# Network bias and scale rows padded to 128 partitions, and nine filler products

## The edit

The bias rows and the two scale rows become tiles of 128 partitions, of which partitions 1 to 127 are set to zero by three memsets; the rows are loaded and written in partition 0, and the load waits for the memsets. The bias products contract over 128 partitions instead of 1. The scale product still reads partition 0 alone. Three filler products (each 128x128 by 128x128, fp32) come ahead of it and six behind it, ahead of the spread product.

```diff
-        row_sb = fb("row_sb", [1, R_END])
+        row_sb = fb("row_sb", [P, R_END])
-        n_scale = [fb(f"n_scale{l}", [1, LAGS]) for l in range(2)]
+        n_scale = [fb(f"n_scale{l}", [P, LAGS]) for l in range(2)]
...
+            sp.wait_ge(zeroed, 3)
+            sp.dma_start(row_sb[0:1], rows).then_inc(rows_in, 16)
...
-                    mm = pe.matmul(MS[0][0:HALF, q:q + 1], n_scale[0][:, HALF * q:HALF * q + HALF], ones[0:1, 0:1],
+                    mm = pe.matmul(MS[0][0:HALF, q:q + 1], n_scale[0][0:1, HALF * q:HALF * q + HALF], ones[0:1, 0:1],
                                    start=True, stop=True)
...
             centred(1)
+            keep_busy(3)
             net_last_scale()
+            keep_busy(6)
             spread_rstd(0)
             keep_busy(3, 4, ident)
...
             dve.memset(eps_col[:], LN_EPS).then_inc(eps_done, 1)
+            dve.memset(row_sb[:, R_BL:R_BR], 0.0).then_inc(zeroed, 1)
+            for l in range(2):
+                dve.memset(n_scale[l][:], 0.0).then_inc(zeroed, 1)
             dve.wait_ge(iota_done, 2)
...
+                if l < 2:
+                    dve.wait_ge(zeroed, 3)
                 if l == 0:
-                    ins = dve.tensor_scalar(n_scale[0][:, half_of(h)], n_rms[:, half_of(h)], 1e-8, None, ALU.add)
+                    ins = dve.tensor_scalar(n_scale[0][0:1, half_of(h)], n_rms[:, half_of(h)], 1e-8, None, ALU.add)
```

More of the change, by code:

```diff
@@ L200, in build @@
         consts, picked, iota_done, idx_done = sem("consts"), sem("picked"), sem("iota_done"), sem("idx_done")
-        eps_done, busy_done = sem("eps_done"), sem("busy_done")
+        eps_done, busy_done, zeroed = sem("eps_done"), sem("busy_done"), sem("zeroed")
         z_done, tau_done, coef_steps = sem("z_done"), sem("tau_done"), sem("coef_steps")
@@ L271, in _ @@
             sp.dma_start(xt[0][:], x[:, 0:NB, :]).then_inc(x_in[0], 16)
-            sp.dma_start(row_sb[:], rows).then_inc(rows_in, 16)
+            sp.wait_ge(zeroed, 3)
+            sp.dma_start(row_sb[0:1], rows).then_inc(rows_in, 16)
             for t in range(1, T):
@@ L402, in _ @@
             pool.wait_ge(spec_done, 1)
-            pool.tensor_tensor(spec[0:1, 0], spec[0:1, 0], row_sb[:, R_BR:R_BR + CH], ALU.add).then_inc(spec_bias, 1)
+            pool.tensor_tensor(spec[0:1, 0], spec[0:1, 0], row_sb[0:1, R_BR:R_BR + CH], ALU.add).then_inc(spec_bias, 1)
             pool.wait_ge(g_mm, 2)
@@ L1097, in net_scale_row @@
                 dve.wait_ge(net_rms, 2 * l + h + 1)
+                if l < 2:
+                    dve.wait_ge(zeroed, 3)
                 if l == 0:
-                    ins = dve.tensor_scalar(n_scale[0][:, half_of(h)], n_rms[:, half_of(h)], 1e-8, None, ALU.add)
+                    ins = dve.tensor_scalar(n_scale[0][0:1, half_of(h)], n_rms[:, half_of(h)], 1e-8, None, ALU.add)
                 else:
                     dve.wait_ge(net_scale, 2 * l + h - 1)
-                    ins = dve.scalar_tensor_tensor(n_scale[l % 2][:, half_of(h)], n_scale[(l - 1) % 2][:, half_of(h)],
+                    ins = dve.scalar_tensor_tensor(n_scale[l % 2][0:1, half_of(h)], n_scale[(l - 1) % 2][0:1, half_of(h)],
                                                    1e-8, n_rms[:, half_of(h)], ALU.mult, ALU.add)
```

## What the kernel has to compute

```
h = tok(x)                               # causal decay filter, 32 x 248 x 128
def rpe_net(idx, Wp, bp, Wl, bl, Wr, br):
    h = idx @ Wp.T + bp                  # one number per lag -> 128 features
    for i in range(3):
        h = relu(srms(h)) @ Wl[i].T + bl[i]
    return relu(srms(h)) @ Wr.T + br
h = h + attn(layernorm(h))               # u * irfft(rfft(v) * rfft(rpe_net)) @ Wo
h = h + ffn(layernorm(h))                # 8 experts, top 2
```

## Where the time went without the edit

| what | us |
|---|---|
| time, median of 3 (lowest, highest) | 183.74 (183.59, 183.79) |
| profiled execution: time, span of the slowest core (core 1) | 183.75, 182.0 |
| spans of cores 0, 2, 3, 6 | 174.5, 174.8, 174.3, 174.7 |
| spans of cores 4, 5, 7 | 171.6, 171.9, 171.7 |
| busy on core 1: TensorE, VectorE, ScalarE, GpSimd | 173.1, 131.9, 125.7, 77.7 |
| mean granted clock, core 1; core 6; core 4 | 0.997; 0.968; 0.979 |
| first memset of VectorE (128x128) | starts 0.91, takes 0.17 |
| VectorE idle before the copy of the lag indices at 1.57 | 0.49 |

### Profiler output for the unedited kernel

One profiled execution on the slowest core, in us unless ns is written; L12 is line 12 of the kernel. 1 busy time (PEld: TensorE's weight loads), 2 busy tenths in 40 slices (PEclk: granted clock), 3 DMA queues, 4 the chain that ended last, 5 costly groups with the idle time before them and its releaser, 6 DMA issues.

```text
span 182.0 us, 2540 instructions; the slowest of 8 cores (171.6 to 182.0 us)
## 1 busy us (share of the span) xinstructions
PE 173.1 (95%) x800; PEld 137.4 (75%) x800; DVE 131.9 (72%) x264; ACT 125.7 (69%) x226; POOL 77.7 (43%) x74
## 2 busy tenths in 40 slices
PE   6999999999999698999999999989999999999981
PEld 6433576989899566989888687858888888888871
DVE  6869344468999999857559475596888667667693
ACT  3442343479999873758688487868788888888850
POOL 7309024004576767653008718443312233331293
PEclk9999999999999999999999999999999999999998
DMA  4999720002990438977172000000001850000001
GB/s 72 283 290 270 173 86 3 0 0 42 250 272 4 61 63 140 282 151 115 44 295 113 4 0 0 2 0 0 4 0 29 244 235 0 4 2 0 0 0 56
DMA packets 4703, 16.31 MB, mean 90 GB/s; under 512 B 605, under 2 KB 1117, under 8 KB 4434
## 3 DMA queue, kind: packets, MB, share of 16 engines
q1 hardware_dynamic: 3538, 11.54, 20.9%
q0 software_dynamic: 1152, 4.62, 13.7%
HBM read 15.62 MB, written 0.54 MB: 89 GB/s over the span
## 4 chain that ended last, share of the span: by engine, by line
PE 78%; DVE 12%; issue 3%; POOL 3%; ACT 2%; DVEq 0%; POOLq 0%; ACTq 0%
PE ps L756 7%; PE ps L760 7%; PE ps L757 7%; PE ps L805 7%; PE ps L779 7%; PE ps L778 7%; PE ps L476 3%; PE ps L482 2%; PE ps L489 2%; PE ps L519 2%; PE ps L452 2%; PE ps L625 2%; PE ps L546 2%; PE ps L454 2%; PE ps L453 2%
## 5 line engine op out<-in xcount | busy, mean ns | idle before, releaser
L1430 DVE TENSOR_TENSOR hid_lo<-hid,hid_hi 128x496 fp32r<-128x496 f32 x63 | 47.1, 749 | 25.1 <-ACT hid_hi L1035 24.6
L1029 ACT ACTIVATE hid<-ps,start_sb 128x496 f32<-128x496 f32 x64 | 43.2, 676 | 18.1 <-PE ps L760 16.0
L434 POOL TENSOR_TENSOR h<-h,scaled 128x496 f32<-128x496 f32 x15 | 25.7, 1716 | 57.7 <-DVE scaled L1388 57.7
L1035 ACT ACTIVATE hid_hi<-hid 128x496 fp32r<-128x496 f32 x63 | 38.4, 609 | 0.0
L756 PE MATMUL ps<-hl,w_hi 128*128 128x496 f32 x64 | 26.3, 410 | 0.0
L778 PE MATMUL ps<-hid_hi,w_hi 128*128 128x496 f32 (+1 forms) x68 | 25.5, 375 | 0.0
L779 PE MATMUL ps<-hid_hi,w_lo 128*128 128x496 f32 (+1 forms) x68 | 25.4, 374 | 0.0
L760 PE MATMUL ps<-hl,w_hi 128*128 128x496 f32 x64 | 24.8, 387 | 0.0
L757 PE MATMUL ps<-hl,w_lo 128*128 128x496 f32 x64 | 24.7, 386 | 0.0
L805 PE MATMUL ps<-hid_lo,w_hi 128*128 128x496 f32 x60 | 23.3, 388 | 0.6 <-DVE hid_lo L1430 0.6
L625 PE MATMUL ps<-inv_hl,y_hi 124*128 124x248 f32 x48 | 14.5, 302 | 1.8 <-POOL y_lo L397 1.8
(11 more groups left out here) (207 smaller groups left out, 349.6 us busy)
## 6 DMA issues: line engine op xcount, KB each, us to landing
cb<-comb_dram SPq DMA_DIRECT2D x8, 496.0 KB, 6.6
w_lo<-w POOLq DMA_DIRECT2D x6, 512.0 KB, 6.6
w_raw<-w SPq DMA_DIRECT2D x4, 512.0 KB, 19.6
w_raw<-w SPq DMA_DIRECT2D x2, 1024.0 KB, 8.8
inv_hl<-inv_parts POOLq DMA_DIRECT2D x1, 961.0 KB, 7.3
xt<-x_t SPq DMA_DIRECT2D x2, 375.0 KB, 6.4
out_t<-h SPq DMA_DIRECT2D x2, 248.0 KB, 4.5
lag_table<-lag_dft SPq DMA_DIRECT2D x1, 480.5 KB
```

The source lines that it names most:

```text
L434: pool.tensor_tensor(h2[t][:], h2[t][:], scaled[e % 2][:], ALU.add).then_inc(added, 1)
L1029: act.activation(hid[j % NH][:], bank[k % 2][:, 0:TOK], ACT.Relu, bias=col(C_B1 + k)).then_inc(hid_r, 1)
L1035: act.activation(hid_hi[j % NR][:], hid[j % NH][:], ACT.Copy).then_inc(hid_h, 1)
L1430: dve.tensor_tensor(hid_lo[k % NR][:], hid[j % NH][:], hid_hi[k % NR][:].bitcast(F32), ALU.subtract).then_inc(hid_l, 1)
```

## Timing with the edit

Change in run time: -5.7%.

The changed kernel takes 172.72, 173.22 and 173.71 us in three executions against 183.59 to 183.87 before: ratio 0.9427, 95% interval 0.9392 to 0.9461. Two more executions stand outside the ratio: one of 188.33 us, in which four cores of one die had a mean granted clock of 0.82 to 0.84, and one of 177.53 us, in which one core spanned 175.8 us. A late core is what the change is meant to cure, and whether the one of that second execution is of the same kind is not shown; taken by itself it is 0.966 of the 183.76 us before. The median of the four timed executions (all but 173.22) is 175.62 us.

What follows compares the result with a forecast made beforehand. The prediction took the slowest core, held at a low TensorE clock, as the bound: 171.6 - 1.0 + 1.6 + 0.5 = 172.7 us, plus 1.75 for the launch, 174.5; it predicted 174.6 us, range 172.4 to 178.0.

Steps and rivals of the forecast that it cites:

- The loss is clock: Core 1 before its first v product: TensorE always busy, so its 37.39 against 27.15 us start comes from the low clock.
- Full arrays raise the late core at about 10.3 us: Layer 0: layer and padded bias products give core 1 an unbroken full stretch from 6.4 to 10.3 us, raising its clock.
- The fillers fit inside the wait: Ahead of core 6's spread product: nine fillers cost 1.9 us inside its 2.03 us wait, saving about 2 us.
- The wait makes the clock fall: Core 6 waits 2.03 us before the spread product, falls at 20 us, then needs 3.65 us for the lag products.
- saving of 1 us: Core 4, spanning 171.6 us: the fillers prevent the clock's second fall and save about 1 us.
- The memsets push the first products back by 0.5 us: Start of the kernel: the memsets delay the first products by about 0.5 us, added to the slowest core's span.
- A late core costs 1.6 us: Core 1 loses about 1.6 us before its clock rises (10.31 against 8.75 us), then follows core 4.
- about 176 us for a core that rises only at 14 us: Case of a later rise, as on core 0: a time of about 176 us.
- The forecast of 188 us: Other side: one-column products keep core 1 low, fillers and memsets add 3.8 + 0.5 to 183.7 us; slower had chance 0.05.

## Afterwards

### Why the prediction was right, and where its terms were off

**The cause.** The time of the kernel before was set by a core whose TensorE clock stayed at 1.2 GHz for some 37 us; with the network's bias products padded to full arrays that ended by about 11 us on all 24 cores traced, and padding and fillers together keep the clock from falling at 17.7 to 24 us. With the padding alone the kernel took 176.2 us, with the fillers alone 185.5, with both 172.7 to 173.7 in three of five executions, before 183.7 (184.1 beside the first two). So the padding is the main cause: it takes off 7.9 us by itself (184.1 to 176.2), and the fillers 2.5 to 3.5 us more once it is there; without it they gain nothing (185.5 against 184.1).

**"The loss is clock" held.** The prediction put the late core's excess down to the clock, since TensorE was busy on it. It was busy without a gap from 4.67 to 37.39 us, and the bias products of layer 0 took 2.02 us there and 1.07 on a core that had risen. The clock column showed 1.00 throughout, as these rows of the view by windows show (window, its length, busy us and instructions of TensorE, its weight loads, VectorE, ScalarE and GpSimd, clock, DMA share, GB/s; core 1 of the kernel before, then core 6):

```profile
4.67:37.39 32.72, 32.72 (x89) 19.26 (x89) 19.40 (x65) 12.70 (x27) 9.26 (x10) 1.00 0.57 152
10.00:20.00 10.00, 10.00 (x19) 2.96 (x18) 6.18 (x14) 3.86 (x11) 4.67 (x3) 1.00 1.08 268
10.00:20.00 10.00, 9.49 (x48) 5.34 (x46) 9.83 (x25) 5.09 (x12) 5.92 (x6) 1.00 1.07 258
```

In the same ten us core 1 ran 19 matmul instructions and core 6 ran 48. The durations decide here, not the column. It misled ahead of a core's first rise only: the fall of core 6 stands in it, with 0.50 from 20.00 us. The Trainium skill, "TensorE: Matmul & The Clock Gate", section "Seeing it yourself", warns that recorded events of the clock gate have been unreliable and should be cross-checked; this trace agrees, with 2.02 against 1.07 us at a recorded 1.00.

**"Full arrays raise the late core at about 10.3 us" held.** The prediction expected the layer and bias products of layer 0, all of them full arrays after the change, to raise it. The clearest evidence leaves out the six products at the start, so that none of them raises a core ahead of the network. The kernel before then has 7 of 16 core spans above 180 us (184.3 us); the changed kernel has none above 173.0 (174.0 and 174.8 us), and its last core rises at about 10.8 us. The two have the same products up to there but for the padding, and the fillers act after 18 us. TensorE was busy from the layer products up to the rise in both. What differs is that half of the work from 6.4 to 10.3 us had one row of the array in use and now has 128. The Trainium skill, same page, section "What's actually happening", says that the low clock is the default, that activity releases it, and that the monitor runs free of the kernel's start, so that the same kernel changes level at different points. The traces agree with it: in the kernel before, the same instructions ran fast from 4.67 us on one core, from 6.4 on another and from 37.6 on a third. What the two kernels without the first products add is that busy time alone did not raise a core.

**"The fillers fit inside the wait" held, their saving was under-sized.** The prediction put nine fillers into the 2.03 us that core 6 waits for VectorE ahead of the spread product. They took 0.77 + 1.44 us from start to next start, 2.2 us where 1.9 was estimated, and the spread product began at 21.57 us as before (21.55), because VectorE sets it. The saving was put at about 2 us for this core, and 4.0 was measured (174.7 to 170.7 us). The lag products gave 1.2 of it (3.1 us from their start to the first v product before, 1.9 after). Some 2.1 came ahead of them: the spread product and the two groups behind it had run at the low level too, so the lag products now begin at 24.07 instead of 26.13 us. Most of the rest is the first v products, slow until 30.2 us before.

**"The wait makes the clock fall" was right in part only, and the fillers are not all of the cure.** The prediction tied the second fall to that wait. In the kernel before, the granted clock of core 6 was already 0.50 from 20.00 us on, half a microsecond into the wait, and on five of its seven raised cores it fell with TensorE busy and no wait at all. This is core 4: two rows of TensorE's timeline, then two of the view by windows.

```profile
16.36 1.13 PE L502 MATMUL ps<-row_sb,n_scale 1*124 1x128 f32 x8
17.48 1.86 PE L519 MATMUL ps<-ht,centre 128*128 128x496 f32 x2
12.50:17.50 5.00, 5.00 (x32) 3.24 (x31) 5.00 (x11) 2.75 (x7) 3.80 (x3) 1.00 1.09 251
17.50:20.00 2.50, 2.50 (x6) 1.05 (x6) 2.33 (x5) 1.33 (x2) 2.36 (x3) 0.54 1.02 243
```

TensorE was busy for 5.00 of 5.00 us, the last 1.1 of them with one-row bias products, and then the centred products took 1.86 us where 1.10 is the full level. The fillers come behind these products and cannot prevent this. Over the three traces with rows of one partition the centred products show such a fall on 11 of the 18 cores that were up (two of seven with the fillers alone), and over the three with padded rows on none of 24, although TensorE was busy there for 4.5 to 5.0 us of the 5.00 up to 17.5. With the padding alone the falls came at 21.5 to 23.8 us, at the end of 2.0 us of waiting or behind it, and on five cores of eight. So for a core like core 4 either half alone gains nothing (first v product at 27.15 us before, at 27.28 with the fillers alone and at 27.35 with the padding alone, on cores up as early) and both together bring it to 25.94. The prediction's saving of 1 us for it was met (171.6 to 170.6 us), but not by the fillers alone, as it had it, and so partly by luck.

**"The memsets push the first products back by 0.5 us" failed.** They pushed nothing: the first sum of squares starts at 4.67 us before and after. VectorE on core 6 after the change (start us, us, line):

```profile
1.11 0.38 DVE L1064 MEMSET row_sb<- 128x384 f32 x1
1.54 1.00 DVE L1066 MEMSET n_scale<- 128x496 f32 x2
2.46 0.93 DVE L1068 CAST idx_f<-idx_i 128x496 f32<-128x496 int32 x1
```

The memsets delay the copy of the lag indices from 1.57 to 2.46 us, but it took 1.81 us before and takes 0.93 now, and so it ends at 3.38 and 3.39.

**"A late core costs 1.6 us" was right in size, but not due each time.** The prediction let the slowest core lose 1.6 us before it rises. In the changed kernel without its first products, the last core rose at about 10.8 us and spanned 172.3 us, 1.5 more than the best. In the profiled execution of the changed kernel itself every core rose by 6.4 us, and the slowest spanned 171.0 us where 172.7 was forecast. Dropping 0.5 for the memsets and 1.6 for a late core gives the measured low end: 171.6 - 1.0 + 1.75 = 172.35, against 172.72. The forecast of 174.6 us therefore lay 0.9 to 1.9 us above the three fastest executions and 1 us below the median of the four timed ones. The prediction also gave about 176 us for a core that rises only at 14 us; the execution of 177.53 us may be of that kind, but this is not shown.

**The forecast of 188 us did not come.** It had the one-column products keep the late core low. They stay in the changed kernel, and no core was first raised later than about 11 us in any trace with padded rows. Its price for fillers on a low core was about right: 1.4 + 2.7 = 4.1 us measured, on the core that stayed low with the fillers alone (3.8 forecast).

**What is open.** Padding the bias products of the last layer was not separated from that of layers 0 and 1, nor the three fillers from the six. The rise is owed to layer 0, since every traced core with padding was up by about 11 us; which layer's padding prevents the fall at 17.7 us is not known. A padded product differs in both operands, the one held in the array and the one streamed through it, and which of them matters was not tried. The one execution of 177.53 us, with one core at 175.8, left no trace. How few rows would do was not tried.

### What to carry to other kernels

When cores with the same program differ by several us, compare the durations of the same instruction on two cores before anything else: twice as long is the clock, whatever the clock column says. A mix of full products with one-row and one-column ones can keep TensorE low for tens of us although it is never idle; contracting over 128 rows with zeros cost no TensorE time here (1.07 against 1.07 us), let the clock rise and kept it from falling. A fall of the clock need not come from a wait: look at the products just ahead of it. A metric of the slowest of eight cores needs a cure for the unluckiest core: fillers that helped five of the other seven were worth nothing until that one was raised.

### What the runs showed of the hardware

- A TensorE that was busy for 32.72 of 32.72 us (4.67 to 37.39 us) stayed at the low level, its products at one row or one column in part, until about 37.6 us.
- A TensorE at the upper level that was busy for 5.00 of 5.00 us fell at about 17.7 us, behind one-row products. With the bias products padded by zeros no core of 24 fell in this stretch.
- Which core it is changes from launch to launch. In seven further executions of the kernel before, 8 of 56 core spans were above 180 us, in six of the seven executions; the one without any took 177.45 us. So its steady time was one or two unlucky cores of eight nearly every time, and not a property of one core.
- A padded bias product was not slower: 1.07 against 1.07 us for four instructions at the upper level. At the low level it was slightly faster, 1.86 against 2.02 us.
- The copy of the lag indices took 1.81 us from 1.57 on and 0.93 us from 2.46 on, beside GpSimd's own memsets in both cases; why was not tried.
